# Window attention: one third of the stack copies moved from SyncE's queue to ScalarE's

### Which function is being tuned?

```python
lx = (lx - mu) * rsqrt(var + EPS) * ln_gamma + ln_beta      # 324 windows x 256 pixels x 192 channels
q, k, v = lx @ Wq.T, lx @ Wk.T, lx @ Wv.T                   # 6 heads of 32
attn = softmax(einsum('bhsd,bhtd->bhst', q, k) * 192 ** -0.5)
out = einsum('bhst,bhtd->bhsd', attn, v)                    # windows added into x, over COUNT
x = x + out / COUNT
x = x + experts(layernorm(x))
```

### What was edited?

The third part of the stack is copied by ScalarE at the end of its odd step, with four DMAs that each carry both windows of the pair; they count on the semaphore of u = 0. SyncE keeps parts 0 and 1, 16 issues a pair. Each use of a slot now counts 12 copies on the first semaphore and 8 on the second, and every wait follows that.

```diff
-COPIES = 12
+COPIES, SINGLE = 12, 8
...
         def stack_uses(turn, pair):
 
-            return pair % SLOTS, 16 * COPIES * (PAIRS_A_TURN // SLOTS * turn + pair // SLOTS + 1)
+            uses = PAIRS_A_TURN // SLOTS * turn + pair // SLOTS + 1
+            return pair % SLOTS, (16 * COPIES * uses, 16 * SINGLE * uses)
...
-                        pe.wait_ge(st_in[i][k % 2], landed)
+                        pe.wait_ge(st_in[i][k % 2], landed[k % 2])
...
-                            act.wait_ge(st_in[slot][u], landed)
+                            act.wait_ge(st_in[slot][u], landed[u])
...
+                def stack_last_part(turn, pair):
+
+
+                    for c in range(3):
+                        bank, before = job(turn, f"qk{c}", pair)
+                        act.wait_ge(w_free[bank], before + 1)
+                    slot = pair % SLOTS
+                    for blk in range(4):
+                        lo = 1 if blk in (2, 3) else 0
+                        act.dma_start(st[slot][2 * HD:3 * HD, :, 3 * blk:3 * blk + 3, :].bitcast(F32),
+                                      nat[blk * HD:(blk + 1) * HD, pair % 2, lo, :, :, :].bitcast(F32)
+                                      ).then_inc(st_in[slot][0], 16)
...
                     for group in groups_beside(k, NORM_AT):
                         normalise(turn, group, 1)
+                    if pair_beside(k, 2) is not None:
+                        stack_last_part(turn, pair_beside(k, 2))
...
-                    for part, lower_of in ((0, ()), (1, (0, 1)), (2, (2, 3))):
+                    for part, lower_of in ((0, ()), (1, (0, 1))):
```

More of the change, by code:

```diff
@@ L821, in _ @@
                 for i in range(SLOTS):
-                    for u in range(2):
-                        sp.wait_ge(st_in[i][u], 16 * COPIES * len(range(i, n // 2 + 2, SLOTS)))
+                    for u, copied in enumerate((COPIES, SINGLE)):
+                        sp.wait_ge(st_in[i][u], 16 * copied * len(range(i, n // 2 + 2, SLOTS)))
                 sp.wait_ge(max_in, 16 * (n + 1))
```

### What did one profiled run look like?

The page is one execution under the profiler, slowest core; times in us unless marked ns, Lnnn a source line. Parts: engine busy times, 40 slices in busy tenths (PEclk is TensorE's granted clock), DMA queues, the critical chain, the costliest instruction groups (busy, mean ns, idle before and its releaser), DMA issues. The chain is left out here.

```text
span 5523.3 us, 143004 instructions
## 1 busy us (share of the span) xinstructions
PE 5132.6 (93%) x39981; PEld 3952.9 (72%) x39981; DVE 4030.5 (73%) x9968; ACT 3781.1 (68%) x8436; POOL 3396.4 (61%) x6621
## 2 busy tenths in 40 slices
PE   4999999999999999999998999996999999999999
PEld 3766676666666666676676766764888888888887
DVE  4666666666666666666666666665999999999998
ACT  3767666666676676676676766764777777777777
POOL 5555554555555555555555555555888888888888
PEclk9999999999999999999999999997999999999999
DMA  3665665665666665665665666663111111111111
GB/s 78 154 160 149 154 159 148 155 156 151 156 153 153 156 156 149 157 156 150 154 156 148 152 158 152 155 155 109 59 62 60 62 62 59 59 62 60 62 62 58
DMA packets 363706, 678.70 MB, mean 123 GB/s; under 512 B 91103, under 2 KB 130267, under 8 KB 362910
## 3 DMA queue, kind: packets, MB, share of 16 engines
q1 hardware_dynamic: 355110, 667.85, 45.9%
q10 hardware_dynamic: 7800, 2.01, 0.2%
HBM read 172.05 MB, written 108.53 MB: 51 GB/s over the span
## 5 line engine op out<-in xcount | busy, mean ns | idle before, releaser
L684 DVE TENSOR_REDUCE neg_max<-ps_s 128x4 f32<-128x1024 f32 x975 | 1190.5, 1221 | 638.3 <-PE ps_s L384 635.5
L529 ACT ACTIVATE prob<-ps_t 128x1024 f32<-128x1024 f32 x972 | 994.8, 1023 | 645.1 <-PE ps_t L400 636.3
L1267 ACT ACTIVATE scaled<-ps_y,gate 128x128 f32<-128x128 f32 x3072 | 875.0, 375 | 431.1 <-PE ps_y L1209 418.8
L421 PE MATMUL ps_o<-prob,v_sb 128*32 128x256 f32 x7776 | 1030.7, 386 | 15.7 <-ACT prob L529 15.7
L384 PE MATMUL ps_s<-st 96*128 96x256 f32 x3900 | 684.3, 299 | 175.2 <-DMA st<-nat 105.3
L1401 DVE SCALAR_TENSOR_TENSOR part<-ps_y,gate,part 128x128 f32<-128x128 f32 x2304 | 790.5, 343 | 31.9
L384 PEld LDWEIGHTS ps_s<-st 96*128 96x128 f32 x3900 | 554.4, 198 | 266.7 <-DMA st<-nat 127.8
L400 PE MATMUL ps_t<-st 97*128 97x256 f32 x3888 | 671.3, 296 | 21.3 <-DMA st<-max_rows 21.1
L421 PE MATMUL ps_r<-prob,ones 128*32 128x256 f32 x5184 | 688.1, 386 | 0.0
L400 PEld LDWEIGHTS ps_t<-st 97*128 97x128 f32 x3888 | 562.4, 194 | 142.7 <-ACT prob L529 74.1
L421 PEld LDWEIGHTS ps_o<-prob,v_sb 128*32 128x32 f32 x7776 | 367.8, 109 | 386.9 <-issue 95.6
(11 more groups left out here) (178 smaller groups left out, 12210.2 us busy)
## 6 DMA issues: line engine op xcount, KB each, us to landing
st<-nat SPq DMA_DIRECT2D x3936, 96.0 KB, 2.2
t_in<-mixed SPq DMA_DIRECT2D x101, 512.0 KB, 3.6
out_dram<-t_out SPq DMA_DIRECT2D x192, 256.0 KB, 2.1
y<-in_x_dram SPq DMA_DIRECT2D x152, 256.0 KB, 2.7
acc<-in_x_dram SPq DMA_DIRECT2D x148, 256.0 KB, 3.0
mixed<-acc SPq DMA_DIRECT2D x111, 256.0 KB, 2.3
mixed<-acc SPq DMA_DIRECT2D x185, 128.0 KB, 2.4
y<-in_x_dram SPq DMA_DIRECT2D x304, 64.0 KB, 2.6
```

The source lines that it names most:

```text
L421: mm = pe.matmul(bank[first:first + HD, cols], left, prob[:, h, half * SEQ:(half + 1) * SEQ], start=(half == 0), stop=(half == 1), tile_po ...
L529: act.activation(prob[:, 2 * pair:2 * pair + 2, :].rearrange("p h s -> p (h s)"), ps_t[:], ACT.Exp, scale=SCALE).then_inc(exp_done, 1)
L684: dve.tensor_reduce(neg_max[:, k % 2, 4 * pair:4 * pair + 4], ps_s[:].rearrange("p (a t) -> p a t", a=4), AX.X, ALU.max, negate=True).then ...
L1267: last = act.activation(scaled[:, p, slot % 2, e - ON_DVE, :], ps_y[y][1][:, (e - ON_DVE) * D:(e - ON_DVE + 1) * D], ACT.Copy, scale=gate[ ...
```

### How fast was the old version?

| what | value |
|---|---|
| median of 3 runs | 5504.74 us |
| profiled execution, its own time | 5525.05 us |
| its span | 5523.3 us |
| PE / PEld busy | 5132.6 us (93%) / 3952.9 us (72%) |
| DVE busy | 4030.5 us (73%) |
| ACT busy | 3781.1 us (68%) |
| POOL busy | 3396.4 us (61%) |
| granted TensorE clock, mean | 0.976 |
| st<-nat issued by SyncE | 3936 issues of 96 KB, 2.2 us to landing |
| idle of PE before the scores (L384) | 175.2 us, of which 105.3 us to DMA st<-nat |

### Faster or slower?

Slower: a run takes 4.3% more time than it did.

The changed kernel takes 5739.19 us (median of 4 runs, 5732.18 to 5743.05); the kernel before took 5504.75 us beside it. The ratio is 1.0427, 95% interval 1.0409 to 1.0445: 234 us slower. The attention alone carries it. ScalarE's last exponential started at 3759.2 us before and at 3980.0 us now, while what follows it to the end of the span is 1764 us before and 1759 us now.

A forecast was written before the change was run, and what follows sets the result against it. TensorE was taken as the engine with least slack, held up by SyncE's stack copies and ScalarE's exponentials. 5504.7 - 150 + 243 = 5598 us, less 15 us of swallowed stalls: 5583 us, range 5430 to 5710 us.

The forecast's parts named there:

- the mechanism on ScalarE: End of an odd step: ScalarE has no room, so four added issues a pair hold the next exponential back by 2.2 us.
- The lighter SyncE queue: Attention, stack copies: eight issues instead of twelve in a pair's first half, out 2.6 us earlier; gain 150 us together.
- The waits for the copies: TensorE's waits for stack copies in the attention: 130 us in all, of which 110 us were counted as gained.
- the part of the slow matmuls behind them: TensorE after a wait for stack copies: matmuls are slow, 1.07 us for four; 40 us more gain.
- ScalarE's issues: End of an odd step: four at 0.6 to 0.74 us, less overlap with the last activation, delay the exponential 2.2 us.
- TensorE was to stand 1.5 us a pair: TensorE waiting for the delayed exponential: 1.5 us a pair over 162 pairs, 243 us in all.
- 15 us were swallowed: Stalls TensorE now has elsewhere will be swallowed by the new stall, put at 15 us: 5598 becomes 5583 us.
- the sum's cost side: Added TensorE stall at the delayed exponential: 243 us, with 15 us of stalls elsewhere swallowed by it.
- 2.2 less 0.3 less 0.3: Exponential held back 2.2 us; 0.3 covered by TensorE's projection of v, 0.3 where ScalarE idled at this place.

### Why was the prediction wrong?

The main cause of the measured outcome: the four DMA issues stand in a row in ScalarE's instruction stream (3.36 us on average) at the end of the odd step, where the next exponential is due and where only about two of them are free. TensorE waits for that exponential, 369.2 us in the trace where it was 74.1 us, and behind part of these waits it runs at 1.2 GHz instead of 2.4. The number that shows it: with the same four DMAs, the same bytes and the same queue, but two of them moved under the activations of the following step, the wait for the exponential was 88.1 us and the kernel took 0.9682 of the time of the kernel before instead of 1.0427.

The prediction was 5583 us, slower, with a range of 5430 to 5710; measured were 5739 us. The direction was right, and so was the mechanism on ScalarE: its issues hold back the exponential. The forecast loss, 78 us, is a third of the measured 234 us. Point by point, with the spans and busy times of the traces:

| kernel | span, us | TensorE busy | idle (span less busy) | clock |
|---|---|---|---|---|
| before | 5523.3 | 5132.6 | 390.7 | 0.976 |
| changed | 5739.1 | 5212.6 | 526.5 | 0.969 |
| third part copied by nobody | 5322.4 | 5060.8 | 261.6 | 0.990 |
| four small DMAs on ScalarE, in a row | 5488.0 | 5094.9 | 393.1 | 0.991 |
| two early, two in the next step | 5340.8 | 5088.4 | 252.4 | 0.989 |

- The lighter SyncE queue was to bring 150 us. With nobody copying the third part the span fell by 201 us: 129 us of idle time and 72 us of busy time. The term was too small by 50 us. The waits for the copies had been read as 130 us, of which 110 were counted as gain; the part of the slow matmuls behind them was put at 40 us and was 72 us.
- ScalarE's issues were to take 0.6 to 0.74 us each and hold the exponential back by 2.2 us. The median issue fits (707 ns), their sum less so: the block of four is 3.36 us on average and the longest single issue 2.07 us. The exponential comes 2.56 us late where it waits behind them (357.8 us in 140 cases).
- TensorE was to stand 1.5 us a pair, 243 us in all, of which 15 us were swallowed. Between the kernel in which nobody copies the third part and the changed one TensorE's idle time grew by 265 us, 1.6 us a pair. This term was small by 37 us only, and that is partly luck: the block was put at 2.4 to 3.0 us and is 3.36, but of it 1.7 us are free and not 0.9 to 1.5. The same 1.7 us come out of the kernel with four small DMAs (2.52 us less 132 us of new idle time over 162 pairs). And the prediction's own terms, 2.2 less 0.3 less 0.3, give 1.6 us and not 1.5.
- **The step that failed** is the sum's cost side: it counted nothing but idle time. The prediction took account of the clock where it gave a gain (40 us) and forgot it where the change makes new waits. TensorE's busy time is 152 us higher in the changed kernel than with nobody copying, for the same 39981 matmuls. So the cost is 265 + 152 = 417 us and not 228, and the sum 417 - 201 = 216 us in the traces. Some 118 us of the 152 go with the clock, as worked out below.

That it is the clock is shown by the granted clock and by the lengths together. After a wait of 2.42 us four matmuls took 1.22 us instead of 0.74, and the granted clock read 0.50 for five microseconds. Between 1000 and 3000 us the clock fell to half in 35 places in the changed kernel, 31 of them at a wait for the exponential. It fell in 4 places with nobody copying the third part, in 4 with four small DMAs and in 5 with two and two large ones, none of them at such a wait. With four small DMAs in a row the waits for the exponential were no longer than 1.7 us between 1000 and 3000 us, the clock stayed at 0.991, and the ps_r matmuls at 385 ns; in the changed kernel the waits reached 3.1 us, the clock is 0.969, and they took 411 ns. With two levels, 0.969 means (1 - 0.969) x 2 x 5739 = 356 us at 1.2 GHz, and 0.991 means 99 us of 5488; the 257 us between them, at half speed, lose 128 us where TensorE is busy throughout, and the busy times differ by 118 us. The Trainium skill, page "TensorE: Matmul & The Clock Gate", section "HAM oscillation — how this bites in real kernels", tells of a kernel that pays the return of the slow clock again at every wait for a transfer; this trace agrees in kind, with a wait for an exponential in the transfer's place and at part of the waits only.

The two halves of the change also explain each other. SyncE had been issuing nearly without pause (22 us of waits for a store to land and 7 us of others in 2000 us), and with a third of its copies made by nobody the kernel took 0.9625 of the time of before. The Trainium skill says on the page "DMA: Bandwidth & Descriptors", section "Issuing engines are not separate DMA queues", that starting DMAs from several engines saves only the time of the sequencer that starts them. For SyncE the trace agrees (16.67 us a pair down to 12.59, though each issue grew from 0.69 to 0.79 us). But here the time saved on one sequencer is spent on another, and ScalarE's sequencer also feeds the exponentials. Four issues of 6 KB in a row, with next to no bytes behind them, already cost 3.2% over none (0.9943 against 0.9625), and two cost nothing (0.9628).

The strongest rival, that the bytes of two queues at once are the cost, falls: with all bytes and the four issues split, the kernel is within 0.6% of the one that leaves them out. What the bytes add in the changed kernel fits a longer block: the block grows by 0.84 us from small to large DMAs, 136 us over 162 pairs, and TensorE's idle time by 133 us. A second rival, that the new layout (two windows in one DMA, 12 and 8 counts) costs by itself, falls: with SyncE issuing these merged copies and ScalarE none, the kernel took 0.9802 of before. A third, that ScalarE loses its time in the three waits put ahead of the issues, falls too: they stand at the same place in the kernel with two small DMAs (0.9628) and in the one with two and two large ones (0.9682).

What stays open: why the block grows from 2.52 to 3.36 us. The DMA engines are fuller around it (0.79 to about 1 against 0.58 and 0.60), but they are as full with the issues two and two (0.88 and 0.99), and there the median issue is 649 ns, not 707. Of the 152 us of busy time some 34 us are already there with the small DMAs at an undiminished clock; the ends of matmuls are modelled, and these stay unexplained.

### What carries over to other kernels?

On ScalarE a DMA issue took 0.6 to 0.8 us of its instruction stream here (medians 610 to 822 ns). It was free where activations already handed over ran beside it and nothing due waited behind it: put issues one or two at a time behind long activations, never in a row ahead of the instruction that the busiest engine needs next, and check that the last one still lands in time, since issues placed too late cost more than issues in a row: with all four spread over the next step TensorE waited 502.3 us for the copies, and the kernel took 1.0837 of the time of before, against 1.0427. Where TensorE is the bottleneck, price a new wait twice: once for the idle time (265 us here), and once for the matmuls behind it at half the clock (some 118 us). And before moving issues to another queue, merge them: fewer and larger DMAs on SyncE's own queue gave 2% here with ScalarE untouched, though TensorE's wait for the row of maxima rose from 39.6 to 117.4 us.

### What did the runs show of the hardware that was not expected?

The price of issues in a row is not in proportion to their time: on ScalarE 1.25 us of them (two) cost nothing, 2.52 us (four small) 175 us a run, and 3.36 us (four large) 440 us. Some 1.7 us are free; the last step is the steepest, and the one with which the clock falls behind the waits. ScalarE's issues ran beside activations already handed over: an issue of 1.67 us (2020.70 to 2022.37) lay under an exponential that began before it and a rounding that began after it at 2021.43. The size of a DMA hardly changes the time of its issue by itself (median 610 ns for 6 KB, 614 ns for 192 KB when spread out), but four large ones in a row take 0.84 us each on average, and four small ones 0.63.
